# Logits of an attention layer through HBM, a 4-byte product in four column groups, and another order at the seam

### What does this kernel compute?

```python
def _gat_heads(x, adj, W, a):
    Wh = jnp.einsum('bnf,hfo->bhno', x, W)
    f1 = jnp.einsum('bhno,ho->bhn', Wh, a[:, :O])
    f2 = jnp.einsum('bhno,ho->bhn', Wh, a[:, O:])
    e = f1[:, :, :, None] + f2[:, :, None, :]
    e = jnp.where(e > 0, e, LEAKY_ALPHA * e)
    e = jnp.where(adj[None, None] > 0, e, NEG_INF)
    attn = jax.nn.softmax(e, axis=-1)
    return jnp.einsum('bhnm,bhmo->bhno', attn, Wh)

h = jax.nn.elu(_gat_heads(x, adj, W_heads, a_heads))
h = jnp.transpose(h, (0, 2, 1, 3)).reshape(B, N, -1)
out = jax.nn.elu(_gat_heads(h, adj, W_out[None], a_out[None])[:, 0])
y = jnp.maximum(out @ w1 + b1, 0.0) @ w2 + b2 + out
z = x + ((y - mean(y)) / sqrt(var(y) + 1e-5) * ln_gamma + ln_beta)
result = (z - mean(z)) / sqrt(var(z) + 1e-5)
```

### What was edited?

- For chunks 1 to 31 the logits come from one product in float32 (4 bytes, not rounded), `logits_cols`: for each of the four batches of the chunk, the 8 vectors (in 32 columns of weights) times the batch's 64 nodes, into the 32 partitions of its own (`QUAD`) of one PSUM bank, four parts of F each. The rounding of the transposed x on ScalarE and VectorE, `logits_of`, `diagonal` and `spread` are gone for them. ScalarE copies the result to `f_cols`, and the DMA writes it to `f_mid` in HBM and reads it back in two forms: f2 of all nodes to each partition (2 loads, into `attn`), and f1 turned so that nodes are partitions (4 loads of single elements, into `logits`).
- The fold at the start makes its result in the same four groups of 32 partitions, each a quarter of F, after a memset of the bank, and one transpose replaces four.
- At the seam, `ident_r` has space of its own and is made at the start; the order of the last chunk's second-layer work among the first two chunks of the feed-forward part is another on TensorE, ScalarE and VectorE.
- In the feed-forward part, the stores of a chunk are issued one chunk later, behind the loads for the next.

```diff
+        x_t_next_in, f_out, f1_in, f2_in = sem("x_t_next_in"), sem("f_out"), sem("f1_in"), sem("f2_in")
+        u_cols_done, f_cols_ps, f_cols_done = sem("u_cols_done"), sem("f_cols_ps"), sem("f_cols_done")
...
-        x_t_his = lambda c, k: x_t_first[:, 2 * k:2 * k + 2, :, :] if first_of(c) else \
-            (x_t_hi, x_t_hi_rest)[k][:, :, :, :]
+        f_by_batch = f_mid.rearrange("(a b r) n -> b a r n", a=CP, b=2)
...
 
-            def load_x_t(c, p):
-                if p == 0:
-                    after(sp, attn_t_ps, c)
-                sp.dma_start(attn_flat[:, p * F:(p + 1) * F], x_t[bass.ts(c * CP + p, P), :])\
-                    .then_inc(x_t_in, 16)
-
-            def both_x_t(c):
+            def load_x_t_first(p):
+                sp.dma_start(attn_flat[:, p * F:(p + 1) * F], x_t[bass.ts(p, P), :]).then_inc(x_t_in, 16)
+
+            def load_x_t_next(c):
+                after(sp, f_cols_ps, c - 1)
                 for p in range(CP):
-                    load_x_t(c, p)
+                    sp.dma_start(x_t_next[:, p, :, :].rearrange("p f n -> p (f n)"), x_t[bass.ts(c * CP + p, P), :])\
+                        .then_inc(x_t_next_in, 16)
+
+            def f_to_memory(c):
+                sp.wait_ge(f_cols_done, c)
+                sp.dma_start(f_mid, f_cols[:, :]).then_inc(f_out, 16)
+
+            def f_from_memory(c):
+                sp.wait_ge(f_out, c * 16)
+                for b, rows in enumerate(both_halves):
+                    f2_rows = f_by_batch[b, :, NH:2 * NH, :].rearrange("a r n -> a (r n)")
+                    sp.dma_start(attn[rows, 0, :, :, :].rearrange("p a h n -> p a (h n)"),
+                                 f2_rows.partition_broadcast(N)).then_inc(f2_in, 16)
+                for b, rows in enumerate(both_halves):
+                    for p in range(CP):
+                        sp.dma_start(logits[rows, p, 0:NH], f_by_batch[b, p, 0:NH, :].rearrange("r n -> n r"),
+                                     allow_slow_non_contiguous=True).then_inc(f1_in, 16)
...
 
             def iteration(c, par, first, last):
                 if first:
-                    both_x_t(1)
+                    load_x_t_next(1)
                 if not last:
-                    for p in range(CP):
-                        load_x(c + 1, p)
+                    load_x(c + 1, 0)
+                    if first:
+                        load_x(1, 1)
+                    f_to_memory(c + 1)
+                    f_from_memory(c + 1)
+                    if has_second(c):
+                        load_x_t_next(c + 2)
+                    if not first:
+                        load_x(c + 1, 1)
...
                 if not first:
                     tail(c - 1, 0)
-                if has_second(c):
-                    both_x_t(c + 2)
                 if not first:
                     tail(c - 1, 1)
...
@@ -363,8 +386,8 @@
                 if isinstance(c, int) and c == 1:
                     tail(LAST, 0)
                     tail(LAST, 1)
-                if not first:
-                    save(c - 1)
+                if not isinstance(c, int) or c > 1:
+                    save(c - 2)
...
             chunks(sp, ff_iteration)
+            save(LAST - 1)
             save(LAST)
...
+            def logits_cols(c):
+
+                pe.wait_ge(x_t_next_in, c * CP * 16)
+                if isinstance(c, int) and c == 1:
+                    pe.wait_ge(u_cols_done, 2)
+                pe.wait_ge(g_lo_done, c * GQ - 1)
+                for ft in range(FT):
+                    for b in range(CB):
+                        last = mm(x_ps[0][b * QUAD:(b + 1) * QUAD, 0:N], u_cols[:, ft * 2 * NH:ft * 2 * NH + QUAD],
+                                  x_t_next[:, b // 2, ft, both_halves[b % 2]], start=ft == 0, stop=ft == FT - 1)
+                last.then_inc(f_cols_ps, 1)
+
             def logits_rows(c):
 
                 pe.wait_ge(x_t_lo_done, (c + 1) * 2)
-                after(pe, g_lo_done, c * GQ - 1)
                 for ft in range(FT):
                     parts = u_then_batch[:, ft * 4 * NH:ft * 4 * NH + P]
-                    mm(x_ps[0][:, 0:T], parts, x_t_his(c, ft // 2)[:, ft % 2, :, :], start=ft == 0, stop=False)
...
                 last.then_inc(logits_ps, 1)
-
-            def spread(c):
-
-                pe.wait_ge(diag_done, (c + 1) * 2)
-                for k in range(2):
-                    last = mm(x_ps[0][:, :], same_batch, diag[:, k, :, :, :].rearrange("p a h n -> p (a h n)"),
-                              start=k == 0, stop=k == 1)
-                last.then_inc(spread_ps, 1)
 
...
                     if not last:
                         if v == (4 if first else 1):
-                            logits_rows(c + 1)
-                        if v == (5 if first else 3):
-                            logits_of(c + 1)
-                        if v == (8 if first else 6):
-                            spread(c + 1)
+                            logits_cols(c + 1)
                         if v == 12:
                             transpose_attn(c + 1)
...
             def ff_iteration(c, par, last, next_turn):
 
                 zeroth, second = first_of(c), isinstance(c, int) and c == 1
-                if second:
-                    attend2(LAST, 0)
                 for dt in range(DT):
                     if zeroth and dt == 3:
                         spread2(LAST, False)
-                    if second and dt == 2:
+                    if second and dt == 1:
+                        attend2(LAST, 0)
+                    if second and dt == 3:
                         attend2(LAST, 1)
                     hidden(c, dt)
                 if zeroth:
                     for p in range(CP):
-                        if p == 1:
-                            transpose_attn2(LAST)
                         transpose_o(1, 1, next_turn, p)
                         result(c, p)
+                    transpose_attn2(LAST)
                 else:
                     if not last:
                         for p in range(CP):
@@ -637,18 +659,18 @@
                         result(c, p)
 
             pe.wait_ge(a_cols_in, 16)
+            pe.wait_ge(u_rows_zero, 1)
             for h in range(NH):
                 pe.wait_ge(wt_in[h], 16)
                 for ot in range(OT):
-                    last = mm(u_rows_ps[0:2 * NH, :], a_cols[:, h, ot, :], wt_raw[:, h, ot, :],
-                              start=h == 0 and ot == 0, stop=h == NH - 1 and ot == OT - 1)
+                    for ft in range(FT):
+                        last = mm(u_rows_ps[ft * QUAD:ft * QUAD + 2 * NH, 0:P], a_cols[:, h, ot, :],
+                                  wt_raw[:, h, ot, ft * P:(ft + 1) * P],
+                                  start=h == 0 and ot == 0, stop=h == NH - 1 and ot == OT - 1)
             last.then_inc(folded, 1)
             pe.wait_ge(const_done, 1)
             pe.wait_ge(u_rows_done, 1)
-            for ft in range(FT):
-                last = transpose(u_ps[:, ft * 2 * NH:(ft + 1) * 2 * NH], u_rows[0:2 * NH, ft * P:(ft + 1) * P],
-                                 ident[0:2 * NH, 0:2 * NH])
-            last.then_inc(u_ps_done, 1)
+            transpose(u_ps[:, 0:P], u_rows[:, :], ident[:, :]).then_inc(u_ps_done, 1)
...
-            def x_t_round(c):
-
-                act.wait_ge(x_t_in, (c + 1) * CP * 16)
-                act.wait_ge(logits_ps, c)
-                act.activation(x_t_hi[:, :, :, :], x_t_raw[:, 0:2, :, :], copy).then_inc(x_t_hi_done, 1)
-                after(act, o_ps, (c - 2) * CP)
-                act.activation(x_t_hi_rest[:, :, :, :], x_t_raw[:, 2:4, :, :], copy).then_inc(x_t_hi_done, 1)
+            def f_cols_out(c):
+                act.wait_ge(f_cols_ps, c)
+                after(act, f_out, (c - 1) * 16)
+                act.activation(f_cols[:, :], x_ps[0][:, 0:N], copy).then_inc(f_cols_done, 1)
...
                     if not first and not last and v == 2:
-                        f_rows_out(c + 1)
+                        f_cols_out(c + 1)
...
 
             def ff_iteration(c, par, first, last):
                 second = isinstance(c, int) and c == 1
-                if second:
-                    out_exp(LAST, 0)
-                    t_round(LAST, LAST % 2, 1)
                 for dt in range(DT):
-                    if dt == 2:
-                        if second:
-                            out_exp(LAST, 1)
-                        if not first:
-                            deviation(c - 1, 0, mean_done, std_done)
+                    if second and dt == 1:
+                        out_exp(LAST, 0)
+                        t_round(LAST, LAST % 2, 1)
+                    if dt == 2 and not first and not second:
+                        deviation(c - 1, 0, mean_done, std_done)
...
+                if second:
+                    out_exp(LAST, 1)
+                    deviation(0, 0, mean_done, std_done)
                 if first:
                     exps2(LAST)
```

(84 more changed lines are left out.)

### Where does the old version spend its time?

How to read it: one execution, slowest core, us unless ns; L and a number is a source line. 1 busy time by engine, 2 the same in 40 slices (tenths; PEclk the granted TensorE clock), 3 DMA queues, 4 the chain that set the end, 5 groups by cost and what they waited for, 6 DMA issues and landing times.

```text
span 2132.3 us, 42609 instructions
## 1 busy us (share of the span) xinstructions
PE 2096.0 (98%) x14182; PEld 1864.7 (87%) x14182; DVE 1487.7 (70%) x3280; ACT 985.2 (46%) x2285; POOL 864.1 (41%) x954
## 2 busy tenths in 40 slices
PE   6999999999999999999999999999999999999997
PEld 3888888888888888888888888888888888999997
DVE  3966666666666666666666666666666668888887
ACT  4544444444444444444444444444444445555554
POOL 3533333333333333333333333333333237777776
PEclk8999999999999999999999999999999999999999
DMA  7000000000000100000000000000000133334342
GB/s 283 21 31 31 30 30 30 30 30 30 30 30 30 32 31 30 30 30 30 30 30 30 30 30 30 30 30 30 30 30 30 42 103 126 140 120 146 118 146 91
DMA packets 62678, 117.26 MB, mean 55 GB/s; under 512 B 5680, under 2 KB 5808, under 8 KB 62640
## 3 DMA queue, kind: packets, MB, share of 16 engines
q1 hardware_dynamic: 62640, 116.78, 16.0%
HBM read 83.20 MB, written 33.55 MB: 55 GB/s over the span
## 4 chain that ended last, share of the span: by engine, by line
PE 94%; DVE 2%; POOL 1%; issue 1%; ACT 1%; DMA 0%; SPq 0%; POOLq 0%; DVEq 0%; ACTq 0%
PE t_ps L506 12%; PE h_ps L492 11%; PE h_ps L494 11%; PE h_ps L493 11%; PE t_ps L507 11%; PE t_ps L508 11%; PE h_ps L596 2%; PE t_ps L610 2%; PE h_ps L598 2%; PE h_ps L597 2%; PE t_ps L612 2%; PE x_ps L473 2%; PE t_ps L611 2%; PE t_ps L473 1%; PE h_ps L473 1%
## 5 line engine op out<-in xcount | busy, mean ns | idle before, releaser
L1285 POOL TENSOR_TENSOR h_lo<-h_full,h_hi 128x256 fp32r<-128x256 f32 x512 | 396.6, 775 | 1049.3 <-ACT h_hi L796 1044.5
L492 PE MATMUL h_ps<-g_hi,wh_hi 128*128 128x256 f32 x2048 | 586.9, 287 | 1.2 <-DVE g_lo L1011 0.8
L494 PE MATMUL h_ps<-g_hi,wh_lo 128*128 128x256 f32 x2048 | 577.3, 282 | 0.0
L493 PE MATMUL h_ps<-g_lo,wh_hi 128*128 128x256 f32 x2048 | 575.8, 281 | 0.0
L1086 DVE TENSOR_SCALAR h_full<-h_full 128x256 f32<-128x256 f32 x512 | 189.8, 371 | 451.0 <-ACT h_full L761 447.9
L761 ACT ACTIVATE h_full<-h_ps 128x256 f32<-128x256 f32 x512 | 196.4, 384 | 518.2 <-PE h_ps L494 518.0
L492 PEld LDWEIGHTS h_ps<-g_hi,wh_hi 128*128 128x128 f32 x2048 | 387.7, 189 | 35.6 <-POOL wh_lo L1279 1.1
L493 PEld LDWEIGHTS h_ps<-g_lo,wh_hi 128*128 128x128 f32 x2048 | 387.7, 189 | 31.4
L506 PE MATMUL t_ps<-wo_hi,h_hi 128*128 128x512 f32 x1024 | 410.9, 401 | 0.0
L507 PE MATMUL t_ps<-wo_lo,h_hi 128*128 128x512 f32 x1024 | 404.3, 395 | 0.0
L508 PE MATMUL t_ps<-wo_hi,h_lo 128*128 128x512 f32 x1024 | 401.2, 392 | 0.0
(11 more groups left out here) (175 smaller groups left out, 3645.9 us busy)
## 6 DMA issues: line engine op xcount, KB each, us to landing
attn<-in_x_t SPq DMA_DIRECT2D x64, 256.0 KB, 2.8
mid<-o_buf SPq DMA_DIRECT2D x64, 256.0 KB, 2.0
o_in<-mid SPq DMA_DIRECT2D x32, 512.0 KB, 4.0
x_again<-in_x SPq DMA_DIRECT2D x32, 512.0 KB, 4.8
out<-res SPq DMA_DIRECT2D x64, 256.0 KB, 2.1
x_raw<-in_x SPq DMA_DIRECT2D x62, 256.0 KB, 2.6
wt_raw<-in_w_heads_t SPq DMA_DIRECT2D x4, 1024.0 KB, 9.0
wh_raw<-in_w_heads SPq DMA_DIRECT2D x4, 1024.0 KB, 14.2
```

Of the source, the lines that this page charges most:

```text
L492: mm(to, w_hi, g_hi[:, h, ft, :], start=ft == 0, stop=False)
L493: mm(to, w_hi, g_lo[:, h, ft, :], start=False, stop=False)
L494: last = mm(to, w_lo, g_hi[:, h, ft, :], start=False, stop=ft == FT - 1)
L1285: tt(h_lo[:, v % RING, :], h_full[:, v % RING, :], h_hi[:, v % RING, :].bitcast(F32), ALU.subtract)\
```

### What were the times without the change?

| what | value |
|---|---|
| time of the profiled execution | 2134.07 us |
| its span | 2132.3 us |
| PE (TensorE, products) busy | 2096.0 us, 98% |
| PEld (TensorE, weight loads) busy | 1864.7 us, 87% |
| DVE (VectorE) busy | 1487.7 us, 70% |
| ACT (ScalarE) busy | 985.2 us, 46% |
| POOL (GpSimd) busy | 864.1 us, 41% |
| chain that ended last | PE 94%, DVE 2%, POOL, ACT and issue 1% each |
| granted TensorE clock, mean | 0.994 |
| 948 to 1001 us, a chunk of the layers | PE busy 53.0 of 53.0 us, DVE 35.6, ACT 23.6, POOL 17.6 |
| 8 to 25 us, the fold | PE busy 16.1 of 17.0 us, DMA 383 GB/s |
| weights to memory on the core | `wt_raw` 4 loads of 1024 KB, 9.0 us to landing; `wh_raw` 4 loads of 1024 KB, 14.2 us |
| `x_raw`, `attn` (x transposed), `mid` | 2.6, 2.8 and 2.0 us from issue to landing, 256 KB each |

### Did it help?

The edit saved 1.8% of the run time.

The changed kernel takes 2095.84 us (median of 4 runs, 2093.36 to 2096.82) against 2133.24 us before (2132.32 to 2134.01): the ratio is 0.982, with a 95% interval of 0.981 to 0.984, 37 us or 1.8% faster.

The account below looks back on a forecast made before the run. TensorE was taken to bound the layers; 26 us from the logits, 5 from the start and 3 from the seam, 34 off 2133, gave about 2099 us, range 2080 to 2124.

Parts of the forecast that it names:

- TensorE bounds the layers, the other engines' work is off the path: In the layers: TensorE is 98% busy, so a chunk gains only its TensorE time; other engines' removed work saves nothing.
- 1.64 us go and about 0.8 come, 0.84 saved in each chunk: Logits in each chunk: removed passes and transposes 1.64 us, new products taken as 0.8, so 0.84 saved, 31 times.
- a floor of 0.44: New logits' products in a chunk: 0.44 us at best, if the four groups of columns run together.
- a bound of 1.9: New logits' products in a chunk: 32 loads with their passes, bounded by the gather at 0.06 us each, 1.9 us.
- If the groups don't overlap, 0.2 us more per chunk than before and the fold gains nothing, 2137: Strongest contrary case: products 1.76 us plus about 0.1 for mode change, 7 us lost, seam's gain kept; slower had chance 0.10.
- 26 us from the logits: Logits' product in the layers: 0.84 us of TensorE time saved per chunk, 31 times, 26 us.
- The fold ends 6 us sooner, 5 of them kept: Fold at the start: ends when the transposed weights land, near 18 us, 6 us sooner; 5 us gained.
- the loads of the plain weights: At the start: these loads keep some of the fold's 6 us, so 5 remain.
- The wait for the identity, 2.0 us, goes, and other small waits perhaps; 2 to 3: Seam: the 2.0 us wait for the rounded identity goes, perhaps other small waits too; 2 to 3 us gained.
- The way through memory has room: Logits' store and reload in each chunk: wanted some 12 us after starting, landings 2 to 3 us each, so room expected.

### Why was the prediction right, and where its terms were off?

The main cause of the 37 us is the logits' product. In each chunk of the layers TensorE is busy all the time (53.0 of 53.0 us before, 51.8 of 51.8 after), and the change takes 0.91 us of its work out: chunks went from 52.73 to 51.82 us. Over 30 chunks that is 27.3 us, and about 2.7 more came in chunk 0 and at the start of chunk 1. That the four groups of 32 columns run together is what makes it a gain: with the same sixteen products all in one group, the kernel took 2136.36 us, as slow as before (2133.24 to 2134.43), and with the groups one after the other 2118.85.

Point by point:

- "TensorE bounds the layers, the other engines' work is off the path." Right. With 1.8 us of VectorE's and 1.1 of ScalarE's work put back in each chunk, the time was 2096.12 us against 2095.84. GpSimd's work was not tried.
- "1.64 us go and about 0.8 come, 0.84 saved in each chunk." The new product costs 0.78 us, by the starts of the products beside it (1.01 us between two that would be 0.24 apart). With 0.91 saved, 1.69 went. The estimate took 0.8 between a floor of 0.44 and a bound of 1.9 without a reason for that place, so that it came so near is luck. The runs give the reason: the 32 passes (a 4-byte product is two) take 0.44 us, which is the floor, as a second set of them, with the product made twice in each chunk, cost 0.45; going into products of 32 columns of weights from those of 128, and back, takes 0.34. The Trainium skill, "TensorEngine Tiling (Array Packing)", "Key Properties", says that a change of the tiling mode drains TensorE, and that different tiles load weights and multiply in parallel. The 0.34 us and the four groups that share one step of 0.056 us agree with it.
- "If the groups don't overlap, 0.2 us more per chunk than before and the fold gains nothing, 2137." The product was 2.10 us with one group (2.34 less 0.24), 0.4 above the 1.69 of before where 0.2 was said, as the entry and the exit were taken as 0.1, for which no row was given, and are 0.34. The run with one group kept the fold's and the seam's gain and still came to 2136.36, so the whole other side would have been near 2140 (estimated as 2136.36 and the fold's 3 to 5).
- "26 us from the logits." About 30 (27.3 and 2.7). The mechanism held; the term was too small. 31 times 0.91 is 28.2, and two waits in chunk 0 that were left out of the sum, for the small copy `f_buf` (0.23 us) and for the diagonal made by GpSimd (0.97 us), went with the old path. The 0.6 that are left are traced to no row.
- "The fold ends 6 us sooner, 5 of them kept." The end was 4.7 us sooner: the last of the transposed weights came at 17.9 and 1.9 us of products stood behind it. 3.9 were left at the first gather (attention times x) and 3.1 at a fixed product of chunk 1. Before, the fold kept TensorE busy for 16 us on end, the steps behind it are 0.12 us (2.4 GHz), and the granted clock fell to 0.50 at 30 us, at the end of a wait of 1.7 us for the diagonal. After, TensorE works in four bursts of 1.9 us with waits of 0.8 to 2.0 between, and the products behind are at 0.21 us steps (1.2 GHz). The reason that was given for a loss, the loads of the plain weights, did not show: no wait of TensorE for them is in the trace. With the old fold alone put back the kernel took 2100.79 us, 5.0 more by the medians and 4.1 by the ratios to the kernel before. So the 5 is the upper end of what was measured, and its reason was not the one given: the lost part is 1.3 us at the fold's end and the lower clock behind it.
- "The wait for the identity, 2.0 us, goes, and other small waits perhaps; 2 to 3." 2.0 up to the first result, and 0.9 over the first two feed-forward chunks, where a wait of 1.4 us for a load of the feed-forward part and two small ones went and one of 1.4 us for VectorE's `ot_lo` came. With the identity alone made late again, the wait of 2.0 us was back and the kernel took 2098.56, 2.7 us more by the medians and 1.3 by the ratios. What the 0.9 comes from no run shows.
- "The way through memory has room." The store of the logits was issued at 931.0 us, the last of the small loads ended its issue at 936.3, landings take 3.1 us in the median and 4.0 at most, and VectorE first read them at 943.8, for a product at 928.1. So 3.5 to 4.4 us were left of the 16 between the product and its use; the four loads of single elements alone take 2.6 us on the queue to issue.
- Not in the sum: 1.0 us in the later feed-forward chunks (11.94 us before, 11.91 after). No run isolates it.

The terms were 26, 5 and 3; measured were about 30, 3 to 5 and 2.9, and 1.0 that was not foreseen. The time of 2095.84 lies 3 us below the 2099 forecast, which is nearer than the terms are: the logits gave 4 us more, and the fold by the trace 2 less.

### What carries over to other kernels?

Where one engine is busy all the time, count only its own starts, from the product before an insertion to the second one behind it: that holds the passes and what changing the form costs. Products with 32 columns of weights belonged in different groups of columns here, with neighbours in the queue in different groups; the same products with one group after the other lost 23 us of 37, and in one group all of it. Put all of them in one place, as entry and exit are paid each time, and look at the instruction queue of the profile when a loop grows: the product made twice cost 14 us by its passes, and 28 more because TensorE's loop had become too long.

### What did the runs show of the hardware?

- Four passes of 4-byte products of 64 columns (each product is two passes) start 0.007 us apart in four groups of columns and take one step of 0.056 us together; in one group each takes that step itself. Going into this form from products with 128 columns of weights, and back, costs 0.34 us.
- A cliff of the loop: 128 more passes and loads in TensorE's loop body (two chunks, 32 passes and 32 loads each) added 118 packets of 16 KB on the instruction queue and some 28 us in the 14 passes of the loop, about 2.2 us at each of the 13 returns to its start, on top of the 14 us that the products took.
- The moment at which TensorE comes up to 2.4 GHz in chunk 0 differs from run to run among kernels that start with the same program. By the steps of the products, which go from 0.21 to 0.12 us, it was at 47.9 us in the profiled run of the changed kernel, at 43.0 in that of the kernel with busier VectorE and ScalarE, and at 39.3 in that of the kernel with the product made twice; a fixed product in chunk 1 started at 103.88, 102.90 and 102.35, the last with 0.9 us of added products before it. With the old fold that product started at 106.93. So the fold's worth at it was 3.1 us by the traces shown and would be 5.5 with the early rise (estimated as 106.93 less 101.45), which could account for the distance between the trace and the 5.0 of the medians. That it also makes up the spread of 3 us in the changed kernel's times is not shown, as only one of these runs has a trace; the fastest of them, 2093.36, is the one with a mean granted clock of 0.994, against 0.998 and 0.999 of the others.
